# One tensor of experts' weights per block of rows, the FFN's last tiles transposed into place, and the recurrent weights as 16-bit copies in DRAM

### What does this kernel compute?

```python
# s of layer 1 (HIDDEN = 1024)
i_raw, f_raw, g_raw = x @ Wi, x @ Wf, x @ Wg
i_raw = causal_depthwise_conv(i_raw, conv_i)      # 4 taps
f_raw = causal_depthwise_conv(f_raw, conv_f)
forget_gate = sigmoid(f_raw)
i = silu(i_raw) * (1.0 - forget_gate)
h = scan(h = f_t * h + i_t)                       # over the tokens
s = (h * rsqrt(mean(h * h) + eps) * g_norm_weight * silu(g_raw)) @ Wo
# ffn of layer 1: 8 experts, 2 per token
gates = softmax(x @ Wg + bg)
topk_gates, topk_idx = top_k(gates, 2)
out = sum over the two of (x @ We[e] + be[e]) * topk_gates / sum(topk_gates)
```

### What does the change do?

- The experts' weights were one tensor, written expert by expert (rows of 32 KB in DRAM). They are now eight tensors, one for each block c of 128 input rows, each with all experts side by side (pieces of 4 KB in DRAM). An expert's place is then the same offset in each tensor, `x + 512 * n`. Before, two loads were issued ahead of the meeting and six during blocks 0 to 2; now six are issued right behind it, and two once the routing is done.
- The transposes of the FFN's last four tiles (13 to 16) are written by ACT straight into `xn1T`, and the routing product reads them there. Their four stores to `xn1_scr` and the load of group 4 are gone.
- The recurrent weights are copied from DRAM to DRAM, as 16 bits, by eight DMA from the GpSimd queue during the FFN (tiles 2 to 9). The loads of `wim` move from the GpSimd queue to SP's; those of the last block go to tensors of their own (`wimF`), right after the last expert block.

```diff
--- before.py
+++ after.py
+    wim_scr = nc.dram_tensor("wim_scr", [KC * 128, 3 * D], BF16, kind="Internal").ap()
...
+    wimF = [alloc("F", "wimF%d" % i, (128, D), BF16) for i in range(3)]
...
     weE8_at = (nc.sbuf_base + 31) // 32 * 32
-    weE8 = alloc("D", "weE8", (128, NEXP * KC * D), BF16)
+    weE8 = [alloc("D", "weE8_%d" % c, (128, NEXP * D), BF16) for c in range(KC)]
...
-        xn1_store(NT - 4)
 
         e.wait_ge(sm("gu_mm"), 6 * NT)
...
-        for g in range(4):
-            xn1T_load(g)
+
+        def wim_load(m, w):
+            nm = "ifg"[w]
+            wt(e, nm + "_mm", (5 if w < 2 else 4) * m)
+            e.dma_start(out=wim[w][:], in_=wim_scr[128 * m:128 * (m + 1), D * w:D * (w + 1)]).then_inc(
+                sm("wim_ld_" + nm), 16)
+
+        xn1T_load(0)
+        e.wait_ge(sm("wimc_st"), 16 * KC)
+        for w in range(3):
+            wim_load(0, w)
+        xn1T_load(1)
         xn1_rows(NT - 3)
-        xn1_store(NT - 3)
         e.wait_ge(sm("x1_st%d" % ((NT - 3) % 2)), 16 * ((NT - 3) // 2 + 1))
         s_load(NT - 1)
         for t in (NT - 2, NT - 1):
             x1_store(t)
             xn1_rows(t)
-            xn1_store(t)
-        e.wait_ge(sm("xn1_st"), 16 * NT)
+        xn1T_load(2)
+        xn1T_load(3)
+        e.wait_ge(sm("xn1_st"), 16 * (NT - 4))
...
-        xn1T_load(4)
...
+                if g == 4:
+                    wim_load(m + 1, w)
...
+        for w in range(3):
+            e.dma_start(out=wimF[w][:], in_=wim_scr[128 * (KC - 1):128 * KC, D * w:D * (w + 1)]).then_inc(
+                sm("wimF_ld"), 16)
         w = T_MAIN * (EM0 + EMN)
-        e.dma_start(out=oT[:, 0:w], in_=oT_scr[:, :]).then_inc(sm("oT_ld"), 16)
+        e.dma_start(out=oT[:, 0:w], in_=oT_scr[:, 0:w]).then_inc(sm("oT_ld"), 16)
+        for m in range(EM0 + EMN, KC - 2):
+            for w in range(3):
+                wim_load(m + 1, w)
...
             elif what == "x1":
-                wt(e, "xn1_st", 16 * i)
-                if i >= 2:
-                    e.wait_ge(sm("tj_mm"), jn[("z", i - 1)] + 1)
-                dst = blocks(xst[:, :])
+                if i + 4 >= NT:
+                    e.wait_ge(sm("gu_mm"), 6 * NT)
+                    dst = blocks(xn1T[:, :], TP)[:, :, 128 * i:128 * (i + 1)]
+                else:
+                    wt(e, "xn1_st", 16 * i)
+                    if i >= 2:
+                        e.wait_ge(sm("tj_mm"), jn[("z", i - 1)] + 1)
+                    dst = blocks(xst[:, :])
...
-        inc(e.tensor_scalar(out=exp_i[:], in0=ex_f[0:1, :], scalar1=float(KC * D), scalar2=None, op0=ALU.mult))
+        inc(e.tensor_scalar(out=exp_i[:], in0=ex_f[0:1, :], scalar1=float(D), scalar2=None, op0=ALU.mult))
...
+            if kind == "X" and 2 <= a < 2 + KC:
+                m = a - 2
+                e.dma_start(out=wim_scr[128 * m:128 * (m + 1), :],
+                            in_=pin["Wifg"][128 * m:128 * (m + 1), :]).then_inc(sm("wimc_st"), 16)
...
-        def wim_load(m, w):
-            nm = "ifg"[w]
-            if m > 0:
-                e.wait_ge(sm(nm + "_mm"), (5 if w < 2 else 4) * m)
-            e.dma_start(out=wim[w][:], in_=pin["Wifg"][128 * m:128 * (m + 1), D * w:D * (w + 1)]).then_inc(
-                sm("wim_ld_" + nm), 16)
-
-        def we_load(i):
-            e.dma_start(out=weE8[:, KC * D * i:KC * D * (i + 1)],
-                        in_=pin["WeE"][128 * i:128 * (i + 1), :]).then_inc(sm("weE_ld"), 16)
-
-        e.wait_ge(sm("gu_mm"), 6 * NT)
-        for w in range(3):
-            wim_load(0, w)
-        e.dma_start(out=be8[:], in_=pin["beE"][0:NEXP, :]).then_inc(sm("weE_ld"), 16)
+        def we_load(c):
+            e.dma_start(out=blocks(weE8[c][:, :], D),
+                        in_=pin["WeE"][:, D * c:D * (c + 1)].rearrange("(x p) n -> p x n", p=128)).then_inc(
+                            sm("weE_ld"), 16)
+
         x1_out(NT - 2)
-        we_load(0)
-        we_load(1)
         x1_out(NT - 1)
...
-        WE = [(2, 3, 4), (5,), (6, 7), ()]
-        for m in range(EM0 + 1):
-            if m > 0:
-                for w in range(3):
-                    wim_load(m, w)
-            if m == EM0 - 1:
-                e.wait_ge(sm("rt_done"), 1)
-            for i in WE[m]:
-                we_load(i)
+        e.dma_start(out=be8[:], in_=pin["beE"][0:NEXP, :]).then_inc(sm("be_ld"), 16)
+        for c in range(6):
+            we_load(c)
+        e.wait_ge(sm("rt_done"), 1)
+        for c in range(6, KC):
+            we_load(c)
...
-        gather(0)
-        gather(1)
-        for m in range(EM0, EM0 + EMN):
-            for i in range(2, 13):
-                gather(13 * (m - EM0) + i)
-            wim_load(m + 1, 0)
-            wim_load(m + 1, 1)
-            gather(13 * (m - EM0 + 1))
-            gather(13 * (m - EM0 + 1) + 1)
-            wim_load(m + 1, 2)
+        for b in range(NB):
+            gather(b)
...
-                for w in range(3):
-                    wim_load(KC - 1, w)
...
+                    x = xst[:, 128 * c:128 * (c + 1)] if i + 4 < NT else xn1T[:, TP * c + 128 * i:TP * c + 128 * (i + 1)]
...
+            wm = wim[w] if m + 1 < KC else wimF[w]
             if g == 0 or (w == 2 and g == 1):
-                e.wait_ge(sm("wim_ld_" + nm), 16 * (m + 1))
-            if m == 0 and w == 0:
+                if m + 1 < KC:
+                    e.wait_ge(sm("wim_ld_" + nm), 16 * (m + 1))
+                else:
+                    e.wait_ge(sm("wimF_ld"), 16 * 3)
...
-                e.wait_ge(sm("weE_ld"), 16 * (NEXP + 1))
+                e.wait_ge(sm("weE_ld"), 16 * KC)
+                e.wait_ge(sm("be_ld"), 16)
             with e.register() as reg:
                 e.reg_load(reg, exp_i[0:1, b:b + 1])
-                x = e.snap(reg, min_val=0, max_val=(NEXP - 1) * KC * D)
+                x = e.snap(reg, min_val=0, max_val=(NEXP - 1) * D)
                 e.wait_ge(sm("xsT_full"), b + 1)
                 for n in range(2):
                     u = 2 * b + n
@@ -1654,14 +1663,15 @@
                     out = pp[4 + u % 3][:]
                     e.matmul(out, ohb[:, b:b + 1].broadcast_to([NEXP, 128]), be8[:, 512 * n:512 * (n + 1)],
                              start=True, stop=False)
+                    o = x + 512 * n
                     for c in range(KC):
-                        o = x + (D * c + 512 * n)
-                        ins = e.matmul(out, xsT[:, 128 * c:128 * (c + 1)], weE8[:, bass.ds(o, 512)],
+                        ins = e.matmul(out, xsT[:, 128 * c:128 * (c + 1)], weE8[c][:, bass.ds(o, 512)],
                                        start=False, stop=(c == KC - 1))
-
-                        for v in ((o,) if c + n > 0 else ()) + (o * 2, o * 2 + weE8_at):
-                            e.free_register(e.to_reg(v))
+                        e.free_register(e.to_reg(o * 2 + (weE8_at + 2 * NEXP * D * c)))
                     ins.then_inc(sm("e_mm"), 1)
+                    e.free_register(e.to_reg(o * 2))
+                    if n == 1:
+                        e.free_register(e.to_reg(o))
                 e.free_register(e.to_reg(x))
...
```

More of the change, by code:

```diff
@@ L77, in build_program @@
     y_scr = nc.dram_tensor("y_scr", [(2 * NTM + NEXP - 1) * 128, D], F32, kind="Internal").ap()
+    wim_scr = nc.dram_tensor("wim_scr", [KC * 128, 3 * D], BF16, kind="Internal").ap()
+    weE_scr = nc.dram_tensor("weE_scr", [NEXP * 128, KC * D], BF16, kind="Internal").ap()
     oT_scr = nc.dram_tensor("oT_scr", [128, 6 * T_MAIN], BF16, kind="Internal").ap()
@@ L1421, in tr @@
                 for c in range(KC):
-                    ins = e.matmul(zo, xst[:, 128 * c:128 * (c + 1)], wg1_sb[:, NEXP * c:NEXP * (c + 1)], start=False,
+                    x = xst[:, 128 * c:128 * (c + 1)] if i + 4 < NT else xn1T[:, TP * c + 128 * i:TP * c + 128 * (i + 1)]
+                    ins = e.matmul(zo, x, wg1_sb[:, NEXP * c:NEXP * (c + 1)], start=False,
                                    stop=(c == KC - 1))
@@ L1605, in l1_part @@
             k, (go, gn), nm = 5 * m + g, GRL[g], "ifg"[w]
+            wm = wim[w] if m + 1 < KC else wimF[w]
             if g == 0 or (w == 2 and g == 1):
-                e.wait_ge(sm("wim_ld_" + nm), 16 * (m + 1))
-            if m == 0 and w == 0:
+                if m + 1 < KC:
+                    e.wait_ge(sm("wim_ld_" + nm), 16 * (m + 1))
+                else:
+                    e.wait_ge(sm("wimF_ld"), 16 * 3)
+            if m == 0 and w == 0 and g < 4:
                 e.wait_ge(sm("xn1T_ld%d" % g), 16)
@@ L1615, in l1_part @@
             for c in range(KC):
-                ins = e.matmul(pp[w][:, 0:gn], wim[w][:, 128 * c:128 * (c + 1)],
+                ins = e.matmul(pp[w][:, 0:gn], wm[:, 128 * c:128 * (c + 1)],
                                xn1T[:, TP * c + go:TP * c + go + gn], start=(c == 0), stop=(c == KC - 1))
```

### Where does the old version spend its time?

The page is one execution under the profiler, slowest core; times in us unless marked ns, Lnnn a source line. Parts: engine busy times, 40 slices in busy tenths (PEclk is TensorE's granted clock), DMA queues, the critical chain, the costliest instruction groups (busy, mean ns, idle before and its releaser), DMA issues.

```text
span 1818.1 us, 27884 instructions; the slowest of 8 cores (1808.0 to 1818.1 us)
## 1 busy us (share of the span) xinstructions
PE 1365.5 (75%) x7584; PEld 675.1 (37%) x7721; DVE 1121.4 (62%) x1911; ACT 1100.3 (61%) x1495; POOL 480.7 (26%) x322
## 2 busy tenths in 40 slices
PE   1266776677655799999999997326569999997566
PEld 1133333343332344555555543113233333433222
DVE  5598889888883667777777745038752333336552
ACT  3466766776764456767676754227776666668660
POOL 3122222222221233434333333110011111115445
PEclk9977778988877899999999998757879999999788
DMA  9423322334435202131323113878633434337977
GB/s 192 133 78 97 111 100 93 128 105 142 137 113 160 98 1 76 63 112 59 117 59 117 59 57 88 156 191 157 108 82 109 128 111 127 113 111 234 241 184 249
DMA packets 107189, 217.92 MB, mean 120 GB/s; under 512 B 49796, under 2 KB 57364, under 8 KB 105252
## 3 DMA queue, kind: packets, MB, share of 16 engines
q1 hardware_dynamic: 93252, 157.38, 27.1%
q0 software_dynamic: 13792, 58.77, 16.2%
HBM read 183.39 MB, written 64.49 MB: 136 GB/s over the span
## 4 chain that ended last, share of the span: by engine, by line
PE 52%; DMA 12%; DVE 10%; ACT 10%; issue 9%; POOL 2%; SPq 2%; ACTq 0%; DVEq 0%; POOLq 0%
PE pp L1659 10%; PE pp L1537 8%; PE pp L1539 8%; PE pp L1553 8%; PE pp L1460 7%; PE pp L1616 4%; PE pp L1430 3%; DMA ubuf<-wg_nat 2%; DMA xbuf<-x_scr 2%; DVE uam L958 2%; DVE qss L1012 2%; DMA oT_scr<-slg 2%; PE pp L1655 1%; DMA xbuf<-xin 1%; DMA wim<-Wifg 1%
## 5 line engine op out<-in xcount | busy, mean ns | idle before, releaser
L1279 POOL TENSOR_TENSOR ubig<-ubig,usc 128x1024 bf16<-128x1024 bf16 (+1 forms) x136 | 251.5, 1849 | 797.3 <-DVE ubig L984 785.5
L1537 PE MATMUL pp<-wgT,xqT 128*128 128x512 bf16 (+1 forms) x798 | 288.0, 369 | 2.2 <-ACT xqT L599 1.3
L1539 PE MATMUL pp<-wuT,xqT 128*128 128x512 bf16 (+1 forms) x798 | 287.2, 368 | 0.9
L1616 PE MATMUL pp<-xn1T,wim 128*128 128x512 bf16 (+1 forms) x882 | 196.8, 375 | 61.6 <-DMA wim<-Wifg 25.5
L958 DVE TENSOR_REDUCE uam<-ubuf 128x64 f32<-128x1024 f32 (+1 forms) x136 | 158.7, 1167 | 93.4 <-ACT ubuf L709 31.9
L1430 PE MATMUL pp<-ident,ubig 128*128 128x128 bf16 x1038 | 92.6, 240 | 151.9 <-POOL ubig L1279 102.5
L547 ACT ACTIVATE ubig<-ubuf 128x1024 f16<-128x1024 bf16 (+1 forms) x136 | 137.8, 1013 | 112.1 <-DVE ubuf L980 112.1
L1659 PE MATMUL pp<-weE,xbuf 128*128 x598 | 180.5, 382 | 5.3 <-issue 4.2
L1553 PE MATMUL pp<-wdT,hqT 128*128 128x512 bf16 x726 | 166.4, 381 | 1.2
L980 DVE TENSOR_TENSOR ubuf<-ubuf,uam 128x1024 f32<-128x1024 f32 (+1 forms) x136 | 158.0, 1162 | 0.1
L946 DVE TENSOR_TENSOR ubuf<-ubuf,pp 128x512 f32<-128x512 f32 x102 | 64.7, 642 | 136.1 <-ACT ubuf L702 136.1
(11 more groups left out here) (228 smaller groups left out, 2472.4 us busy)
## 6 DMA issues: line engine op xcount, KB each, us to landing
y_scr<-xbuf SPq DMA_DIRECT2D x78, 256.0 KB
xbuf<-xin SPq DMA_DIRECT2D x34, 512.0 KB, 5.6
weE<-WeE POOLq DMA_DIRECT2D x8, 2048.0 KB, 25.6
ubuf<-wg_nat SPq DMA_DIRECT2D x22, 512.0 KB, 4.7
ubuf<-wu_nat SPq DMA_DIRECT2D x22, 512.0 KB, 3.6
s_scr<-s_t SPq DMA_DIRECT2D x17, 512.0 KB, 2.8
s_b<-s_scr SPq DMA_DIRECT2D x17, 512.0 KB, 5.3
xr<-xin SPq DMA_DIRECT2D x17, 512.0 KB, 6.4
```

Of the source, the lines that this page charges most:

```text
L1279: e.tensor_tensor(out=out, in0=out, in1=each16(usc[r], nb), op=ALU.mult).then_inc(sm("u_full"), 1)
L1537: e.matmul(pp[2 * (s % GP)][:, 0:n], lhs, wgT[:, IFF * k + o:IFF * k + o + n], start=(k == 0), stop=(k == KC - 1))
L1539: ins = e.matmul(pp[2 * (s % GP) + 1][:, 0:n], lhs, wuT[:, IFF * k + o:IFF * k + o + n], start=(k == 0), stop=(k == KC - 1))
L1616: ins = e.matmul(pp[w][:, 0:gn], wim[w][:, 128 * c:128 * (c + 1)], xn1T[:, TP * c + go:TP * c + go + gn], start=(c == 0), stop=(c == KC - 1))
```

### What were the times without the change?

| what | value |
|---|---|
| time, median of 3 runs | 1819.54 us (1816.29 to 1874.06) |
| the profiled execution's own time | 1819.98 us |
| its span, slowest core | 1818.1 us (cores 1808.0 to 1818.1) |
| busy: PE, VectorE (DVE), ScalarE (ACT), GpSimd (POOL) | 75%, 62%, 61%, 26% |
| chain that ended last: PE, DMA, DVE, ACT, issue | 52%, 12%, 10%, 10%, 9% |
| expert matmuls (L1659) | 180.5 us busy |
| recurrent matmuls (L1616) | 196.8 us busy |
| HBM read, written | 183.39 MB, 64.49 MB |

### What was expected?

SP's late load was taken to bound the FFN drain, ACT and DVE blocks 0 to 2, PE the expert stage, transfers the last block's stretch. Sum: 1819 - 15 (drain and blocks) - 35 - 15 + 2 = 1756 us, range 1725 to 1795.

### Did it help?

The kernel now needs 3.4% less time.

The changed kernel takes 1754.25 us (median of 4 runs, 1752.12 to 1765.0) against 1819.19 us before, a ratio of 0.966 with a 95% interval of 0.962 to 0.970: 65 us less. One disturbed run of each kernel, 1874.06 us before and 1847.18 us after, is left out of the ratio.

A forecast was written before the change was run, and what follows sets the result against it.

The forecast's parts named there:

- The expert stage: Expert matmuls, PE's alone: address arithmetic cut from three operations to one, 0.45 us for each of 78 halves, 35 us off.
- The last block's weights: After the experts: weights that held up the chain by 24.3 us are loaded ahead of the gathers, 15 us off.
- The drain of the FFN: FFN's end: the last x1 tile waits for SP's late load of s; transfers leave its way, 20 us off.
- Recurrent blocks 0 to 2: Blocks after the drain, paced by ACT and DVE: with 4 KB pieces short stores pass sooner, 20 us off.
- the late loads: Experts' eight loads after the meeting, about 20 us each, ending near 1335; so 15 of the 40 us gain kept.
- The copies in the FFN: During the FFN: eight copies cost a short issue each, 2 us added.

### Why was the prediction right, and which of its terms were wrong?

The forecast was 1756 us, and the kernel took 1754.25, 65 us less than before. The stretches named below are medians of the eight cores. The main cause of the result is the one named for the largest term: **PE worked out an address with three register operations ahead of each expert matmul, and the array waited for it; with one tensor for each block of input rows one operation is enough.** With the tensors joined again in the changed kernel, and nothing else, the expert stage went from 256.2 back to 290.7 us, and with the split alone in the kernel before it fell from 291.3 to 259.3. That is 35 of the 65 us. Point by point:

- **The expert stage, 35 us forecast: right**, 35.1 us measured. The size was read from the trace: eight expert matmuls took 2.43 us and eight with fixed addresses 1.89; now both take 1.9. The Trainium skill, in "Advanced Engine Details and Errata", section "Sequencer Loop", has it that the sequencer pushes engine instructions into a queue and starts control instructions in ucode. From that one expects register work to be hidden as long as it takes less time than the array, and the runs agree: with one or two operations for each matmul the stage took 256.2 and 255.9 us, with three 290.7. In the traces the sequencer needs 0.112, 0.205 and 0.306 us for a weight load, a matmul and one, two or three operations, and the array 0.216 us for a matmul. The forecast said only that going from three to one would free PE; that two are as good was not in it.
- **The last block's weights, 15 us forecast: right**, 14.0 us (99.0 to 85.0). Before, the chain held one wait of 24.33 us for them on the slowest core; on core 4 it was 22.51, and with the change PE waits there 1.3 us for them. The transfers around them fill that stretch before and after, so less than that wait was won. This part was not undone by itself; that every kernel with the old place of the load took 98 to 99 us and every one with the new place about 85 speaks for it.
- **The drain of the FFN, from its last down matmul to the first routing matrix, 20 us forecast: direction right, size off**, 34.0 us (57.1 to 23.1). The forecast took SP's late load of s as the cause but sized it too small: it explains nearly all of the 34 us. On the slowest core POOL's first use of that load began 36.2 us after the start of the last down matmul before, and 3.6 us after. The forecast also named the experts' first two loads among the causes. With these put back ahead of the meeting, the point between the two phases where the engines wait for each other, in the changed kernel, POOL's use came only 2.4 us later, so they alone were not it; SP's transfers of xn1 by way of DRAM had to be there. Before, SP's issue of one store ahead of the load of s took 17.7 to 27.2 us on the eight cores; in the changed kernel, with or without the two loads put back, it took 0.33 at most. SP's transfers were not put back by themselves, so whether they alone would do it stays open. That kernel lost 20.7 us of the drain in another way, since POOL's drain at the meeting then took 27.9 us. So the full gain of the drain took both: SP's transfers gone, and the loads behind the meeting.
- **Recurrent blocks 0 to 2, from there to the first expert matmul, 20 us off for stores that pass sooner, and 25 on for the late loads: each was mis-sized, and the reason for the second was wrong.** Pieces of 4 KB did shorten the stores' waits, by about 11 us (139.7 to 128.5 with the split of the experts' tensor alone in the kernel before). The six loads in one burst cost more than that won, but not because the experts waited for their weights, as forecast: these had landed by about 1310, 25 us before the first expert block at 1335. The burst held up the short transfers instead. The loads of `wim`, which SP now issues, took 13.07, 10.16 and 4.32 us of the chain, and one store of oT 11.99. The stretch is 150.4 us, with 42.0 us of DMA waits in its part of the chain, against 139.0 and 20.1 us where two of the loads had been put back ahead of the meeting. What the move of the `wim` loads to SP's queue did there was not tried by itself. Drain and blocks together gave 23.3 us where 15 had been forecast.
- **The copies in the FFN, 2 us forecast: wrong in kind.** The forecast priced their issue on POOL, about 0.5 us each. What they cost arises on another engine: while a copy is in flight, SP's issue of a store takes about 4 us in place of 0.33. The load of the next tile's x stands behind it and so is late, ACT waits for it, and PE loses about 5 of 60 us while they run. Added alone to the kernel before, they cost 10.3 us of the FFN stretch; in the changed kernel it is 7.6 us longer than before.

So the total was met in part by luck: the drain and the blocks gave 8 us more than forecast, the copies took 6 us more.

### What carries over to other kernels?

Where a matmul's address comes from a register, count the register operations between two matmuls, at about 0.10 us each here, and lay the tensor out so that they fit under the matmul's own time: with 512 columns two just did, one does with room. Compare the time of eight such matmuls with eight of fixed address to see if it matters. Price a transfer that runs in the background by what it makes late, not by its issue: ask which engine has to issue a transfer while it runs, which load stands behind that in the same queue, and which engine must drain with it in flight. And when an experiment is to add instructions, count them in its trace before its time is believed.

### What did the runs show of the hardware that was not expected?

- A register operation on PE's sequencer takes about 0.10 us, whether it needs the result of the one before or not. With a weight load and a matmul of 512 columns, one, two and three operations take the sequencer 0.112, 0.205 and 0.306 us; the array takes 0.216 us. So the stage of 624 matmuls took 256.2, 255.9 and 290.7 us: what looks like a step is an even price that stays hidden up to two operations, with 0.01 us to spare.
- A large load whose source is cut into pieces of 4 KB in place of rows of 32 KB was no faster itself (14.2 to 45.0 us to landing over the eight cores, against 15.3 to 40.6), but the longest wait for a store of 128 KB beside it fell from 20.0 to 21.0 us to 8.7 to 11.5.
- While a DRAM-to-DRAM copy of POOL's was in flight, one issue of a DMA on SP took 4.0 to 4.5 us in place of 0.33 and ended 0.3 to 0.7 us before the copy landed (four tiles on core 7 of the kernel before with the copies added). SP's issue 1.4 us ahead of it, with the same copy in flight, took 0.52 us, so a copy in flight is not all that it takes; what else does, these runs do not show.
- POOL's drain took 24.4 to 32.9 us with two loads of its own queue in flight and ended about 1.0 us after the second had landed, on all eight cores of the one kernel that had them in flight; with none in flight it took 4.1 to 4.3 us. So the instruction seems to wait for the DMA that its engine started.
